# Summing eight experts by one chain on VectorE, and another order of work at an image's beginning

### Which function is being tuned?

```python
def _mamba(u, Wi, cw, Alog, dtb, Dp, nw, Wo):
    zxbcdt = u @ Wi                                  # z, x, B, C, dt
    xBC = silu(causal_depthwise_conv4(xBC, cw))
    dt = jax.nn.softplus(dt + dtb)
    dA = jnp.exp(dt * -jnp.exp(Alog))
    # h = dA*h + dt*x*B ; y = C.h, over 4096 tokens
...
def _L1_ffn_ref(x, router_w, router_b, expert_w, expert_b):
    router_probs = jax.nn.softmax(x @ router_w + router_b, axis=-1)
    top_p, top_i = jax.lax.top_k(router_probs, 2)
    top_p = top_p / jnp.sum(top_p, axis=-1, keepdims=True)
    expert_out = jnp.einsum('bnd,edc->bnec', x, expert_w) + expert_b
    gathered = jnp.take_along_axis(expert_out, top_i[..., None], axis=2)
    return jnp.einsum('bnk,bnkc->bnc', top_p, gathered)
```

### What does the change do?

The eight experts' products are summed on VectorE by seven steps of multiply and add, each reading 128 columns of PSUM, behind a first product that ScalarE makes; ScalarE also copies the tile's gate row. GpSimd's part is gone, and it adds the next image's positions without waiting for the experts. At an image's beginning the first two x projections and convolutions go ahead of the softplus, the steps are projected into other banks, the second half's softplus is cut in two around the first half's sums, and the sums are split in pairs of blocks. The subtraction of the split is one operation with a per-partition factor of 0 or -1, so that one ScalarE copy takes the place of two.

```diff
 # VectorE, experts
-                def weigh(h, e, s):
-                    dve.wait_ge(gates_ready, b + 1)
-                    dve.wait_ge(expert_mm, HEAD + e + 1)
-                    dve.wait_ge(half_ready, HEAD + e - 1)
...
-                    v.tensor_tensor(mix[h][:], (px, pd)[h][:].rearrange("c (e n) -> c e n", e=NE),
-                                    gate.unsqueeze(2).broadcast_to([P, NE, P]), ALU.mult).then_inc(weighed, 1)
-
-                def quarter(h, e):
-                    dve.wait_ge(half_ready, HEAD + e + 1)
-                    dve.wait_ge(comb_mm, HEAD + e - 1)
-                    v.tensor_tensor(quarter_sum[h], half_sum[h][:, 0:2, :], half_sum[h][:, 2:4, :],
-                                    ALU.add).then_inc(quarter_step, 1)
-                    dve.wait_ge(quarter_step, e + 1)
-                    v.tensor_tensor(quarter_sum[h][:, 0, :], quarter_sum[h][:, 0, :], quarter_sum[h][:, 1, :],
-                                    ALU.add).then_inc(quarter_ready, 1)
+                def weigh(h, e):
+                    dve.wait_ge(first_ready, e + 1)
+                    for r in range(1, NE):
+                        if r > 1:
+                            dve.wait_ge(chain_step, e * (NE - 2) + r - 1)
+                        ins = v.scalar_tensor_tensor(expert_sum[h], (px, pd)[h][:, r * P:(r + 1) * P], gate_row[h][:, r:r + 1],
+                                                     expert_sum[h], ALU.mult, ALU.add)
+                        ins.then_inc(chain_step if r < NE - 1 else weighed, 1)
...
+                with dve.Fori(1, NS // 2) as s2:
                     e = dve.snap(b * NS + s2 * 2)
                     for h in range(2):
-                        weigh(h, e + h, s2 * 2 + h)
-                        quarter(1 - h, e + h - 1)
-                        finish(1 - h, e + h - 3, s2 * 2 + h - 3)
+                        weigh(h, e + h)
+                        finish(h, e + h - 2, s2 * 2 + h - 2)
 # ScalarE, experts
+                def copy_tile(h, e, s):
+                    act.wait_ge(expert_mm, HEAD + e - 1)
...
+                    af(xst[h], brf[1][:, cols], ACT.Copy).then_inc(xst_ready, 1)
+                    act.wait_ge(weighed, HEAD + e - 1)
...
+                    af(gate_row[h], gate, ACT.Copy).then_inc(row_copied, 1)
+
+                def weigh_first(h, e):
+                    act.wait_ge(expert_mm, HEAD + e + 1)
+                    act.wait_ge(comb_mm, HEAD + e - 1)
+                    act.wait_ge(row_copied, e + 1)
+                    af(expert_sum[h], (px, pd)[h][:, 0:P], ACT.Copy, scale=gate_row[h][:, 0:1]).then_inc(first_ready, 1)
...
+                with act.Fori(1, L // (2 * P)) as s2:
                     e = act.snap(b * (L // P) + s2 * 2)
                     for h in range(2):
+                        weigh_first(h, e + h - 2)
+                        copy_tile(h, e + h, s2 * 2 + h)
 # TensorE, experts
-                    pe.wait_ge(quarter_ready, HEAD + e + 1)
+                    pe.wait_ge(weighed, HEAD + e + 1)
...
-                    mm(o, quarter_sum[h][:, 0, :], ident[:], start=False, stop=True).then_inc(comb_mm, 1)
+                    mm(o, expert_sum[h], ident[:], start=False, stop=True).then_inc(comb_mm, 1)
 # GpSimd
-                        pool.wait_ge(weighed, HEAD + e + h + 1)
-                        pool.wait_ge(quarter_ready, HEAD + e + h - 1)
-                        pool.tensor_tensor(half_sum[h], mix[h][:, 0:4, :], mix[h][:, 4:8, :], ALU.add).then_inc(half_ready, 1)
+                        pool.tensor_tensor(sv[:], epsy[:], epsy[:], ALU.mult).then_inc(image_begun, 1)
 # TensorE, beginning of an image
+                pe.wait_ge(staged, HEAD + (b * (NG + 1) + 1) * NBR)
+                project_x(0, 0, (0, 1), x_mm)
+                project_x(0, 0, (2,), bc_mm)
                 for t in range(NT):
...
+                    if t == 1:
+                        pe.wait_ge(x_copied, HEAD + b * (CONVS + 1) + 1)
+                        project_x(1, 0, (0, 1), x_mm)
+                        pe.wait_ge(bc_copied, HEAD + b * CONVS + 1)
+                        project_x(1, 0, (2,), bc_mm)
 # ScalarE, splitting the sums
-            def split_decays(cut, b):
-                cols = slice(cut * CT, (cut + 1) * CT)
-                act.wait_ge(cum_mm, b * CUTS + cut + 1)
-                af(cum[0:96, cols], (pyy, pd)[cut % 2][0:96, :], ACT.Copy).then_inc(cum_high, 1)
-                act.wait_ge(cum_rest, b * CUTS + cut + 1)
-                af(cum[32:64, cols], cr[cut % 2][32:64, :], ACT.Copy)
-                af(cum[64:96, cols], cr[cut % 2][64:96, :], ACT.Copy).then_inc(cum_mid, 1)
-                act.wait_ge(cum_low, b * CUTS + cut + 1)
-                af(cum[64:96, cols], cr[cut % 2][64:96, :], ACT.Copy).then_inc(cum_ready, 1)
+            def split_decays(cuts, b):
+
+                for cut in cuts:
+                    act.wait_ge(cum_mm, b * CUTS + cut + 1)
+                    af(cum[0:96, cut * CT:(cut + 1) * CT], (pyy, pd)[cut % 2][0:96, :], ACT.Copy).then_inc(cum_high, 1)
+                for cut in cuts:
+                    act.wait_ge(cum_rest, b * CUTS + cut + 1)
+                    af(cum[0:96, cut * CT:(cut + 1) * CT], cr[cut % 2], ACT.Copy).then_inc(cum_mid, 1)
+                for cut in cuts:
+                    act.wait_ge(cum_low, b * CUTS + cut + 1)
+                    af(cum[64:96, cut * CT:(cut + 1) * CT], cr[cut % 2][64:96, :], ACT.Copy).then_inc(cum_ready, 1)
 # VectorE, beginning of an image
-                for half in range(2):
-                    step_bias(half, b)
-                softplus(0, b)
-                softplus(1, b)
-                for half in range(2):
-                    scale_factors(half, b)
-                    for cut in (2 * half, 2 * half + 1):
-                        split_sums(cut, b)
                 for r in range(1, TAPS):
                     for t in range(XT):
                         convolve(0, 0, b, b * CONVS, r, t)
...
                 for r in range(1, TAPS):
                     for t in range(XT):
                         convolve(1, 1, b, b * CONVS + 1, r, t)
+                step_bias(0, b)
+                softplus(0, b, 0, len(LOG1P))
+                step_bias(1, b)
+                softplus(1, b, 0, len(LOG1P) // 2)
+                scale_factors(0, b)
+                split_sums((0, 1), b)
+                softplus(1, b, len(LOG1P) // 2, len(LOG1P))
+                scale_factors(1, b)
+                split_sums((2, 3), b)
```

More of the change, by code:

```diff
@@ L144, in hybrid_kernel @@
         cum = sb("cum", [P, L + UT], BF16)
+        lower = sb("lower", [P, 1])
         sums = sb("sums", [P, 8])
@@ L172, in hybrid_kernel @@
                .rearrange("c (s e) -> c s e", e=NE) for i in range(4)]
-        half_sum = [y4[i][:].rearrange("c j (e n) -> c (j e) n", n=P) for i in range(2)]
-        quarter_sum = [y.rearrange("c (e n) -> c e n", n=P) for y in (inside[:, 0, :], inside[:, 1, :])]
+        expert_sum = [y4[i][:, 0, 0:P] for i in range(2)]
+        gate_row = [y4[i][:, 1, 0:NE] for i in range(2)]
         C = slice(DS, P)
@@ L227, in hybrid_kernel @@
             ("power_copied", "powers_in", "factors_ready", "split_step", "factors_split", "branch_normed"))
-        factors_mm, quarter_step = sem("factors_mm"), sem("quarter_step")
+        factors_mm, chain_step, row_copied = sem("factors_mm"), sem("chain_step"), sem("row_copied")
         proj_in, experts_in = sem("proj_in"), sem("experts_in")
@@ L234, in hybrid_kernel @@
         skip_made = sem("skip_made")
+        past_cleared, lower_set = sem("past_cleared"), sem("lower_set")
         sums_dve, sums_step = sem("sums_dve"), sem("sums_step")
@@ L246, in hybrid_kernel @@
             ("proj_copied", "squares_ready", "rstd_ready", "k_ready", "q_ready", "xst_ready"))
-        ln_ready, half_ready, quarter_ready, x_copied, x_tap0, bc_tap0 = (sem(n) for n in
-            ("ln_ready", "half_ready", "quarter_ready", "x_copied", "x_tap0", "bc_tap0"))
+        ln_ready, first_ready, x_copied, x_tap0, bc_tap0 = (sem(n) for n in
+            ("ln_ready", "first_ready", "x_copied", "x_tap0", "bc_tap0"))
         dtx_ready, lna_ready, cum_ready, acc_ready, xbc_ready, mix_ready = (sem(n) for n in
@@ L384, in _ @@
         def _(pool):
-            head_start(pool, (staged, hd_ready, half_ready))
+            head_start(pool, (staged, hd_ready))
             pool.memset(ones[:], 1.0)
@@ L463, in _ @@
                 with pool.Fori(0, L // (2 * P)) as s2:
-                    e = pool.snap(b * (L // P) + s2 * 2)
                     rows = bass.ds(s2 * ROWS, ROWS)
@@ L470, in _ @@
                             pool.wait_ge(local_mm, (b + 1) * LOCAL_PE)
+                            pool.wait_ge(xp_ready, (b + 1) * SLABS + s2)
                         else:
                             pool.wait_ge(row_added, b * SLABS + s2 + 2)
-                        pool.wait_ge(weighed, HEAD + e + h + 1)
```

(131 more changed lines are left out.)

### What did one profiled run look like?

One profiled execution on the slowest core, in us unless ns is written; L12 is line 12 of the kernel. 1 busy time (PEld: TensorE's weight loads), 2 busy tenths in 40 slices (PEclk: granted clock), 3 DMA queues, 4 the chain that ended last, 5 costly groups with the idle time before them and its releaser, 6 DMA issues.

```text
span 9304.4 us, 203706 instructions
## 1 busy us (share of the span) xinstructions
PE 7641.9 (82%) x58428; PEld 4734.3 (51%) x58428; DVE 8049.0 (87%) x14655; ACT 5104.6 (55%) x12218; POOL 1489.2 (16%) x2378
## 2 busy tenths in 40 slices
PE   5888778887788877888778887788877888778887
PEld 3655345553455534655345553455534655355553
DVE  6999679996799967999679996799967999679996
ACT  5666246652566525665256652566525665256652
POOL 1111111111111121111211112111121110211102
PEclk9999899998899989999899998899988999899998
DMA  1000000000000000000000000000000000000000
GB/s 36 2 2 9 22 15 2 2 9 23 14 2 2 9 24 14 2 2 9 24 14 2 2 9 25 13 2 2 10 25 12 2 2 12 23 12 2 2 13 23
DMA packets 153927, 101.29 MB, mean 11 GB/s; under 512 B 102529, under 2 KB 137097, under 8 KB 150793
## 3 DMA queue, kind: packets, MB, share of 16 engines
q1 hardware_dynamic: 153096, 93.07, 3.4%
HBM read 67.40 MB, written 25.62 MB: 10 GB/s over the span
## 4 chain that ended last, share of the span: by engine, by line
DVE 49%; issue 27%; PE 17%; DVEq 4%; ACT 2%; POOL 0%; ACTq 0%; SPq 0%; DMA 0%; POOLq 0%
DVE arena L1204 12%; DVE mix L1276 5%; DVE wide L1245 4%; DVE arena L1215 4%; DVE xd L1263 3%; DVE wide L1243 3%; DVE zg L1299 3%; PE px L745 3%; DVE state L1282 2%; PE pd L830 2%; DVE gm L1260 2%; DVE arena L1339 2%; PE px L503 1%; DVE mix L1516 1%; DVE mix L1166 1%
## 5 line engine op out<-in xcount | busy, mean ns | idle before, releaser
L1204 DVE SCALAR_TENSOR_TENSOR arena<-pre,conv_w,arena 128x256 f32<-128x256 f32 x4752 | 2160.9, 509 | 37.2 <-ACT arena L917 32.9
L439 POOL TENSOR_TENSOR arena<-state,dec 128x128 f32<-128x128 f32 x1024 | 508.8, 505 | 5762.1 <-DVE state L1282 5285.7
L982 ACT ACTIVATE ebuf<-pd 128x1024 f32<-128x1024 f32 x1032 | 1054.6, 1022 | 496.0 <-DVE mix L1276 496.0
L1276 DVE SCALAR_TENSOR_TENSOR mix<-ebuf,gm 128x1024 f32<-128x1024 f32 x1024 | 1247.6, 1218 | 0.0
L536 PE MATMUL px<-ust,w_in 128*128 128x256 f32 x3216 | 886.6, 387 | 0.0
L662 PE MATMUL pyy<-mix,xd 128*32 128x128 f32 x16384 | 660.7, 279 | 227.4 <-DVE mix L1276 227.3
L581 PE MATMUL pd<-shared,cum 128*128 128x512 bf16 x2064 | 621.0, 383 | 155.1 <-DMA shared<-cum_dram 155.1
L1263 DVE TENSOR_TENSOR xd<-pt,wd 128x512 f32<-128x512 f32 x1024 | 697.3, 681 | 0.0
L536 PEld LDWEIGHTS px<-ust,w_in 128*128 128x128 f32 x3216 | 620.8, 194 | 87.4 <-issue 0.4
L662 PEld LDWEIGHTS pyy<-mix,xd 128*32 128x32 f32 x16384 | 385.7, 109 | 520.4 <-DVE mix L1276 361.9
L977 ACT ACTIVATE btok<-pt 128x64 f32<-128x64 f32 x1032 | 219.5, 213 | 738.1 <-PE pt L593 738.0
(11 more groups left out here) (255 smaller groups left out, 15464.9 us busy)
## 6 DMA issues: line engine op xcount, KB each, us to landing
arena<-in_x SPq DMA_DIRECT2D x9, 2048.0 KB, 9.1
shared<-cum_dram SPq DMA_DIRECT2D x1032, 6.0 KB
zg<-in_x SPq DMA_DIRECT2D x64, 256.0 KB, 2.9
out<-br SPq DMA_DIRECT2D x128, 128.0 KB, 1.7
shared<-pairs_dram SPq DMA_DIRECT2D x8, 1024.0 KB, 5.2
power_dram<-power SPq DMA_DIRECT2D x512, 1.0 KB
cum_dram<-cum SPq DMA_DIRECT2D x24, 192.0 KB, 2.1
shared<-local_dram SPq DMA_DIRECT2D x8, 576.0 KB, 3.4
```

Of the source, the lines that this page charges most:

```text
L982: af(ebuf[:].rearrange("c h t -> c (h t)"), pd[:], ACT.Exp).then_inc(ebuf_ready, 1)
L1204: ins = v.scalar_tensor_tensor(o, pre[k % 2][:, t, r:r + UT], conv_w[:, i, t, r:r + 1], o, ALU.mult, ALU.add)
L1276: v.scalar_tensor_tensor(mix[j][:], ebuf[:], 1.0, gm[j][:].unsqueeze(1).broadcast_to([P, NH, P]), ALU.min, ALU.mult).then_inc(mix_ready, 1)
```

### What were the times without the change?

| what | number |
|---|---|
| profiled execution | 9306.26 us, span 9304.4 us |
| VectorE busy | 8049.0 us (87%) |
| TensorE busy | 7641.9 us (82%), granted clock 0.949 of full speed |
| ScalarE / GpSimd busy | 5104.6 us (55%) / 1489.2 us (16%) |
| one image's expert loop, first product to last addition | 1103.20 to 1204.52 us |
| VectorE: gate product (1024 columns) / quarters (256) / last quarter (128) / residual from PSUM (128) | 1.22 / 0.43 / 1.22 / 0.27 us |
| ScalarE: copy of 128 columns / of 6 columns | 0.31 / 0.21 us |
| next image's step projections on TensorE, start to end | 1206.95 to 1230.56 us |
| softplus, both halves, on VectorE | 1231.20 to 1248.67 us |
| projection of one x tile set (6 matmuls, full precision) | 2.70 us |

### Did it help?

The edit cost 0.76% of the run time.

The kernel with the change took 9371.77 us (median of four runs, 9353.85 to 9385.09) against 9300.18 us for the kernel before (9294.48 to 9304.71): ratio 1.0076, 95% interval 1.0058 to 1.0094. It is slower by some 72 us; 9190 us was forecast.

The account below looks back on a forecast made before the run. VectorE was taken to set the expert stage's pace, with ScalarE's turn between chains making 3.1 us a tile. From 9296 us, experts add 15 and beginnings take off 120: about 9190 us, range 9130 to 9260.

Parts of the forecast that it names:

- The experts' loop: Expert stage: a tile goes from 3.04 us to 3.1 us; over 256 tiles the stage loses about 15 us.
- ScalarE's turn: Between two expert chains: row copy and first product (0.2 and 0.31 us), with hand-overs 0.5 to 0.6 us.
- Its sum: Whole kernel: 9296 + 15 for the experts - 120 for eight image beginnings = about 9190 us.
- the strongest way to the other side: Experts: ScalarE's turns take 1 us, a tile 3.6; experts lose 140, beginnings give 100: 9336 us; slower by over 0.2%: 0.07.
- The beginning: An image's beginning: net gain about 15 us an image, 120 us for eight.
- the stretch from the last sum to the first scan step: Image's beginning: the convolutions and work behind them, putting the scan 13.8 us behind the last sum, go under VectorE's 24 us wait.
- splitting in pairs: Image's beginning: 7 us for two blocks instead of 6.78 us each, up to 13 us less, part moving into the projection wait.
- The price of a step: Experts' chain on VectorE: 274 + 60 ns for the gate pointer, 0.36 us with the wait; seven are 2.5 us.

### Why was the prediction wrong?

**Main cause.** The kernel with the change is 72 us slower (9371.77 against 9300.18 us) because each tile's first expert product, which ScalarE makes, waits for the chain of the tile before. ScalarE's queue holds, in this order, the copy of a gate row into a buffer that this chain still reads, and then the product. So VectorE stands idle between two chains for 0.74 us, and for 1.06 us where ScalarE's loop closes in between. A tile takes 3.57 us instead of 3.04. The expert loops grew from 815 to 937 us, while the new beginning gave back 73 us. With four gate rows in place of two, at loops of four tiles, the kernel fell from 9349.52 to 9247.40 us; with four sum buffers too, to 9197.13 us, 1.2% under the kernel before. The seven steps took 2.66 to 2.67 us in all of these. The chain is thus not what made the experts slower; the turns between the chains are.

**The experts' loop was mis-sized; here the forecast failed.** It said that a tile would take 3.1 us, made of 2.5 us for seven steps and 0.5 to 0.6 us for ScalarE's turn, 15 us in all over 256 tiles. The mechanism was in it: that the first product is queued behind a row copy that waits for the chain before. The sizes were too small. The steps took 0.351 us each and 0.386 us from one to the next, 2.67 us for seven. The turn took 0.90 us in the mean: 0.12 us from VectorE's last step to the row copy, 0.23 to 0.54 us until the product, 0.39 us until VectorE. The forecast had counted the two instructions and next to nothing for what lies between, and it took the product at 0.31 us, the price of a plain copy, where it measured 0.37 us. Its sum had no term for the closing of ScalarE's loop, which cost nothing in the kernel before, where ScalarE was idle for 2.6 to 2.9 us in each tile. The excess is (3.57 - 3.10) x 256 = 120 us, against some 107 us by which the loops missed the forecast (122 against 15), since an image's first and last tiles are not in that pace. These 107 us are the larger part of the 182 us between 9190 and 9372; some 47 us are the beginning's. With loops of four tiles the expert loops fell by 27 us, for 64 closings fewer.

**In the experts, the strongest way to the other side was what happened.** The forecast named it, a tile at 3.6 us through ScalarE's turns, the experts losing 140 us, the beginnings giving 100, 9336 us in all, and gave all slower outcomes a chance of 7 in 100. The chain alone, without the new beginning, cost 144 us. The beginnings gave 73 us and not 100, hence 9372 and not 9336 us. The chance was much too low for a term whose three hand-overs had not been taken from any row, and which stands between two chains 256 times.

**The beginning was right in direction and too large in size.** 120 us were forecast for eight images; the profile shows 73 us, and the new beginning alone made the kernel 71.5 us faster (9237.35 against 9308.88 us). Three parts of it, in the second image. First, the stretch from the last sum to the first scan step shrank from 12.7 to 7.4 us, as the convolutions went under VectorE's wait. The forecast had it at 13.8 us, counted from a copy's start and not from its end, and let all of it go. But the sums' way through DRAM stays: TensorE could start on them only 4.2 us behind the last sum, and in the kernel before this way (4.0 us) had run beside the convolutions. Second, the softplus did not begin earlier: its first step came 26.7 us behind the last residual before and 27.8 us after. It needs the first half's projections alone now, and they were ready on TensorE at 23.0 us, later than they had been (16.2 us) by the two x projections and the waits for ScalarE's copies; VectorE was still at the second convolution then, for which it had waited 7.54 us for ScalarE's tanh. Third, from the first softplus step to the last sum it took 45.5 us before and 41.9 after, only 3.7 us less, where the forecast had up to 13 us from splitting in pairs.

**What ate the pairs' gain.** The cut in the second half's softplus. With that softplus in one piece the kernel took 9337.56 us, and the beginnings fell by a further 39 us, to 612 us. The cut filled no wait of VectorE. With it VectorE waits 1.83 and 0.47 us at the first pair, since that pair begins before TensorE and ScalarE have it ready; with the softplus in one piece ahead of the pair, it does not wait there at all. And the six steps that were put behind the pair delayed TensorE's sums of the second half by 7.8 us and made VectorE wait 3.86 and 2.22 us later. The forecast had treated the pair splitting by itself and had no term for the cut. Without the cut its sizes nearly come out: from the first softplus step to the last sum it took 35.0 us, 10.5 us less than before the change, and the beginnings were shorter by 112 us in all, where 120 were forecast.

**What was right.** The price of a step, 0.33 us with 60 ns in it for the pointer, was nearly right: it took 0.351 us, and the residual, an addition with no pointer on the same 128 columns, 0.277 us. That the two parts add up, as the sum assumed, holds: apart they give +144 and -72 us, together +72 us.

**A small part is left over.** With GpSimd's position additions in the attention stage and no longer between the experts, the stretch from the mixing to the router took 1545 to 1556 us in the six profiles that have the experts' chain, and 1540 and 1536 us in the two that don't. From image to image it varies by more than that difference: 189.6 to 196.8 us within the kernel before, so of 6 us over eight images not much can be said. VectorE's multiply of 512 columns there took 0.684 us in the median and up to 1.171 us, where the kernel before had at most 0.693 us; GpSimd's additions beside it took 1.06 and 1.13 us instead of 0.61 and 0.68:

```profile
1012.36 0.68 POOL L411 TENSOR_TENSOR xp<-xp,pos 128x256 f32 x1
...
1013.73 1.06 POOL L405 TENSOR_TENSOR xp<-arena,pos  x1
...
1015.35 1.13 POOL L411 TENSOR_TENSOR xp<-xp,pos 128x256 f32 x1
...
1013.03 6.22 DVE L1487 TENSOR_TENSOR br<-br  x8 [13.33 <-ACT br L1101]
```

These lines are of the kernel with the change, GpSimd's and VectorE's timelines of the same stretch. The Trainium skill, page "SBUF — State Buffer", section "Who interferes with whom", says that a VectorE instruction with two inputs in SBUF contends with a GpSimd instruction that reads SBUF; these durations agree. That this overlap is the whole of the 6 to 16 us was not tested, and the scan's +8 us was not looked into.

### What carries over to other kernels?

When work moves from a saturated engine to an idle one and back, list every hand-over between the two dependent pieces and take each from a row: here 0.5 to 0.6 us was assumed, 0.90 us was found, and there are 256 of them. Ask of each instruction in the helper's queue whether it waits for something that the critical one behind it doesn't need; two more small buffers (8 and 128 columns for each of two tiles), with loops of four tiles, turned a loss of 0.8% into a gain of 1.2%. Filling one engine's wait with work that another engine needs soon can make waits instead: with the cut softplus VectorE waited 8.9 us an image over the two pairs of sums (1.83, 0.47, 3.86, 2.22 and 0.47 us), with the whole one 2.2 us. Cut a chain only where nobody waits for its end.

### What did the hardware show that was not expected?

- Closing a loop on ScalarE costs 0.33 us of idle time in the profile (0.54 us instead of 0.23 us from the start of one instruction to the start of the next). An engine off the critical path hides this; once its output is on the path, it counts each time round. The Trainium skill, page "Advanced Engine Details and Errata", section "Control Flow Timing", gives about 108 ns for a compare-and-branch. The pause here is three times that. In this trace the branch itself is the smaller part: its record is 45 ns long, and two register instructions of the loop, of 35 and 111 ns, stand beside it.
- Seven dependent steps of 128 columns, each 0.351 us, follow each other at 0.386 us, so VectorE stands idle for 35 ns between them. An instruction that need not wait for the step before starts sooner: the residual behind a chain's last step starts 0.27 us after that step's start, before it has ended. Against that, each dependent step comes 0.12 us later. Whether two chains step by step in turn would save it was not tested; in the kernel with four sum buffers it could give little, as TensorE is busy there for 98% of the loop.
- From VectorE's last step to the start of the waiting copy on ScalarE pass 0.12 us, and from the start of ScalarE's product of 0.37 us to the step on VectorE that waits for it 0.39 us.
